# Edge lengths, fills and block tables of a graph network moved off VectorE

**Profile.** The page is one execution under the profiler, slowest core; times in us unless marked ns, Lnnn a source line. Parts: engine busy times, 40 slices in busy tenths (PEclk is TensorE's granted clock), DMA queues, the critical chain, the costliest instruction groups (busy, mean ns, idle before and its releaser), DMA issues.

```text
span 3991.2 us, 107346 instructions
## 1 busy us (share of the span) xinstructions
PE 3446.4 (86%) x29290; PEld 2896.2 (73%) x29291; DVE 3308.7 (83%) x6453; ACT 2902.0 (73%) x3881; POOL 2781.9 (70%) x2702
## 2 busy tenths in 40 slices
PE   3459999999999699999999996888886888878887
PEld 3438888888888577777777776888885777757775
DVE  6789999999999788888888887888876887768876
ACT  2139999999999599999999994555533566646665
POOL 4347777777777477777777765787754777657774
PEclk9989999999999899999999997887777999989999
DMA  6011111111111321111111111111101222222221
GB/s 81 28 14 24 26 24 24 24 24 24 24 24 26 21 29 31 29 31 31 29 31 29 31 30 28 32 32 32 32 19 28 45 44 42 37 35 45 43 41 29
DMA packets 284088, 125.43 MB, mean 31 GB/s; under 512 B 178942, under 2 KB 258770, under 8 KB 284054
## 3 DMA queue, kind: packets, MB, share of 16 engines
q1 hardware_dynamic: 186838, 89.52, 9.7%
q0 software_dynamic: 83104, 29.07, 8.5%
q10 hardware_dynamic: 14112, 6.43, 0.7%
HBM read 123.01 MB, written 1.78 MB: 31 GB/s over the span
## 4 chain that ended last, share of the span: by engine, by line
PE 37%; POOL 23%; issue 21%; DVE 10%; DMA 4%; DVEq 4%; POOLq 0%; ACT 0%; SPq 0%; ACTq 0%
POOL gb L463 17%; PE ps L769 10%; PE ps L785 10%; PE ps L891 6%; POOL gb L453 6%; PE ps L840 2%; PE ps L775 2%; PE ps L683 2%; PE ps L907 2%; DMA eat<-vtab 2%; DMA gb<-table,idx 1%; DVE oht L1428 1%; DVE rest L1038 1%; DVE xt L1158 1%; PE ps L903 1%
## 5 line engine op out<-in xcount | busy, mean ns | idle before, releaser
L463 POOL DMA_INDIRECT gb<-table,idx x1568 | 1618.0, 1032 | 565.1 <-issue 451.3
L453 POOL DMA_INDIRECT gb<-table,idx x1029 | 1077.1, 1047 | 500.2 <-issue 441.7
L769 PE MATMUL ps<-big,oh 128*128 128x290 f32 (+1 forms) x7840 | 1264.9, 308 | 1.7 <-DVE big L1198 1.7
L769 PEld LDWEIGHTS ps<-big,oh 128*128 128x128 f32 x7840 | 1071.3, 191 | 124.6 <-DVE big L1198 2.2
L785 PE MATMUL ps<-w,ht 128*128 128x320 f32 x3136 | 1008.5, 444 | 119.0 <-DVE xt L1158 106.5
L563 ACT ACTIVATE oh<-iota_f,src_n 128x640 fp32r<-128x640 f32 x1372 | 1024.7, 815 | 0.0
L566 ACT ACTIVATE oh<-oh,ones 128x2560 fp32r<-128x2560 f32 (+1 forms) x392 | 849.4, 2167 | 12.8
L785 PEld LDWEIGHTS ps<-w,ht 128*128 128x128 f32 x3136 | 556.5, 191 | 380.5 <-DVE xt L1158 176.4
L1158 DVE TENSOR_TENSOR xt<-ps,gb 128x640 f32<-128x640 f32 x784 | 642.0, 819 | 77.6 <-PE ps L785 25.9
L649 ACT ACTIVATE rest<-rest,dst_f x1220 | 382.9, 389 | 317.7 <-PE ps L907 265.9
L1166 DVE TENSOR_REDUCE msg<-xt 128x80 f32<-128x1280 f32 (+1 forms) x392 | 580.2, 1480 | 0.0
(11 more groups left out here) (226 smaller groups left out, 2897.0 us busy)
## 6 DMA issues: line engine op xcount, KB each, us to landing
gb<-table,idx POOLq DMA_INDIRECT x2597, 2.4
eat<-in_eat SPq DMA_DIRECT2D x196, 192.0 KB, 2.4
eat<-vtab SPq DMA_DIRECT2D x98, 160.0 KB
eat<-vtab SPq DMA_DIRECT2D x49, 288.0 KB
eat<-vtab SPq DMA_DIRECT2D x98, 128.0 KB
rest<-in_edge_attr ACTq DMA_DIRECT2D x98, 64.0 KB, 1.9
idx<-in_src SPq DMA_DIRECT2D x245, 4.0 KB
idx<-in_dst SPq DMA_DIRECT2D x196, 4.0 KB, 1.5
```

Source lines behind the costliest of these rows:

```text
L453: nc.gpsimd.indirect_dma_start(out=(gb if p == 2 else gr)[:, b, t, 0:tabw[p]], out_offset=None, in_=tabs[p], in_offset=bass.IndirectOffset ...
L463: nc.gpsimd.indirect_dma_start(out=gb[:, b, t, 0:tabw[p]], out_offset=None, in_=tabs[p], in_offset=bass.IndirectOffsetOnAxis(ap=idx[:, b, ...
L769: mm = nc.tensor.matmul(out, oh5[:, b, t, c * P:(c + 1) * P], big[:, b, t, 0:W], start=False, stop=False, skip_group_check=True)
```

**Timings so far.**

| what | us |
|---|---|
| median of 3 runs (3992.43 to 4000.93) | 4000.78 |
| span of the profiled execution | 3991.2 |
| VectorE busy over the span | 3308.7 |
| POOL busy over the span | 2781.9 |
| first one-hot step of the segment mean (L1033) | starts at 24.75 |
| last matmul of the segment mean (L746) | starts at 216.93 |
| table stored for the gathers (L330) | starts at 228.07 |
| fourth gather of layer 0 (L463) | starts at 240.05 |
| first product of layer 0 (L1158) | starts at 258.55 |
| cast of dst_i to dst_f (L981) | starts at 10.58 |
| transfer of dst_i, issued at 0.73 | lands after 9.7 |
| two one-hots late in the segment mean (L1038, at 208.54) | 1.30 |

**Reference program.**

```python
edge_index = jnp.stack([src, dst])
# layer 0: segment mean of the edge features over dst
sums = segment_sum(edge_attr_16, dst); counts = segment_sum(ones, dst)
x = layernorm(x + sums / where(counts > 0, counts, 1))
# layer 1: two rounds of an edge-weighted convolution
rhat = edge_vec / (norm(edge_vec, axis=-1, keepdims=True) + 1e-12)   # edge_vec = edge_attr_3
sh1 = rhat * sqrt(3)
w = relu(edge_attr_48 @ w1 + b1) @ w2 + b2        # per edge
msg_s = einsum('ei,eij->ej', x[dst], wa) / 4
msg_v = einsum('ei,eij,ec->ejc', x[dst], wb, sh1) / 4
out = seg_mean(concat([msg_s, msg_v]), src)
# ... batch norm, a second round with its own weights, layernorm
# then an edge network on edge_attr_2 and two graph convolutions
```

**Patch.** The squares of the edge vectors and their sum are made by POOL in 13 portions of three operations during the segment mean, and ScalarE takes the square root after its last part. The group of a source is no longer counted by four comparisons but by a scaling and a rounding. POOL fills eat and ht. The table for single tiles (win) is made at the end of layer 0. The smallest dst is found by a minimum and not by the maximum of a negated copy. Waits are split accordingly.

```diff
...
 EPS = 1e-5
+ROUND = 1.5 * 2.0 ** 23
 DUMP = NP_ - 1
...
         iota_i = xtf.bitcast(I32)
-        rsq = xtf[:, 0:NSUP * T * 3]
+        rq4 = xtf[:, 0:NSUP * T * 3].rearrange("p (s t c) -> p s t c", t=T, c=3)
         iota_f = sb("iota_f", [P, NP_])
...
             nc.gpsimd.iota(pid_i[:, :], [[0, 1]], base=0, channel_multiplier=1).then_inc(s_iota, 1)
+            nc.gpsimd.memset(eat[:, :, :], 0.0).then_inc(s_pad, 1)
+            nc.gpsimd.memset(ht[:, :, :], 1.0).then_inc(s_hfill, 1)
             pool.wait_ge(s_ext, 1)
...
                                         vals[:, r, :, :, D + 1:2 * D + 1], ALU.subtract).then_inc(ea_lo, 1)
+
+            def lengths(k, n):
+                rows = bass.ds(k * 2 * R, n)
+                v = rhat[:, rows, :, :].rearrange("p s t c -> p (s t) c")
+                q = rq4[:, rows, :, :].rearrange("p s t c -> p (s t) c")
+                out = rn[:, rows, :].rearrange("p s t -> p (s t)")
+                nc.gpsimd.tensor_tensor(q, v, v, ALU.mult).then_inc(s_len, 1)
+                pool.wait_ge(s_len, k * 3 + 1)
+                nc.gpsimd.tensor_tensor(out, q[:, :, 0], q[:, :, 1], ALU.add).then_inc(s_len, 1)
+                pool.wait_ge(s_len, k * 3 + 2)
+                nc.gpsimd.tensor_tensor(out, out, q[:, :, 2], ALU.add).then_inc(s_len, 1)
...
                     low_part(i * R + r, r)
+                    if r == 1:
+                        pool.wait_ge(s_rhat, 16)
+                        lengths(i, 2 * R)
             low_part(PAIRS - 1, 0)
+            lengths(PAIRS // R, NSUP % (2 * R))
...
             mid_part(PAIRS - 1, 0)
+            act.wait_ge(s_len, 3 * (PAIRS // R + 1))
+            nc.scalar.activation(rn_root, rn[:, :, :].rearrange("p s t -> p (s t)"), ACT.Sqrt).then_inc(s_lroot, 1)
             node_root()
             node_root()
-            root(rn_root, rn[:, :, :].rearrange("p s t -> p (s t)"))
             act.wait_ge(s_par, 16 * 21)
...
+                if l == 0:
+                    act.wait_ge(s_hfill, 1)
+                    act.wait_ge(s_srct, 1)
                 if l == 1:
...
+            def group_of(out, node):
+
+                link(V.tensor_scalar(out, node, 1.0 / CW, 0.5 / CW - 0.5, ALU.mult, ALU.add))
+                link(V.tensor_scalar(out, out, ROUND, -ROUND, ALU.add, ALU.add))
+
             roots = [1]
...
-            def square_root(v, root, tmp, k):
-
-                dve.wait_ge(s_sqo, k)
+            def square_root(v, root, tmp, k=0):
+
+                if k:
+                    dve.wait_ge(s_sqo, k)
                 link(V.tensor_scalar(tmp, root, 1e-30, None, ALU.max))
...
             link(V.memset(parts[0][:, :, :, 2 * MF + 1:2 * MF + 2].bitcast(F32), 0.0))
-            link(V.memset(eat[:, :, :], 0.0))
             for l in range(2):
...
             link(V.tensor_copy(dst_f[:, :, :], dst_i[:, :, :]))
-            link(V.tensor_scalar(neg_dst[:, :, :], dst_f[:, :, :], -1.0, None, ALU.mult))
-            link(V.tensor_reduce(ext[:, 0, :], dst_f[:, :, :], AX.X, ALU.max))
-            V.tensor_reduce(ext[:, 1, :], neg_dst[:, :, :], AX.X, ALU.max).then_inc(s_ext, 1)
+            V.tensor_reduce(ext[:, 0, :], dst_f[:, :, :], AX.X, ALU.max)
+            link(V.tensor_reduce(ext[:, 1, :], dst_f[:, :, :], AX.X, ALU.min))
+            V.tensor_scalar(ext[:, 1, :], ext[:, 1, :], -1.0, None, ALU.mult).then_inc(s_ext, 1)
+            link(V.tensor_scalar(pid_c[:, :], iota_f[:, 0:NC], float(P), pid_f[:, 0:1], ALU.mult, ALU.add))
...
             link(V.tensor_copy(blk[:, :, :], blk_i[:, :, :]))
             link(V.tensor_reduce(blk2[:, 0, :], blk[:, 0, :].rearrange("p (j b) -> p j b", b=2), AX.X, ALU.max))
             link(V.tensor_reduce(blk2[:, 1, :], blk[:, 1, :].rearrange("p (j b) -> p j b", b=2), AX.X, ALU.min))
-            for bl, table, n in ((blk, win, NSUP), (blk2, win2, PAIRS)):
+            def window_table(bl, table, n):
                 cn, cu, wf = cnt_w[:, 0:n], cum_w[:, 0:n], win_f[:, 0:n]
                 link(V.tensor_tensor(cn, bl[:, 0, :], bl[:, 1, :], ALU.subtract))
                 link(V.tensor_scalar(cn, cn, 1.0, None, ALU.add))
...
                 link(V.tensor_scalar(cu, cu, 1024.0, None, ALU.mult))
                 link(V.tensor_tensor(wf, wf, cu, ALU.add))
                 link(V.tensor_copy(table[:, :], wf))
+
+            window_table(blk2, win2, PAIRS)
             for w in range(2):
                 for h in range(2):
                     dve.sem_inc(oh_ready[w][h], BIAS)
...
             dve.wait_ge(s_src, 16)
             link(V.tensor_copy(src_f[:, :, :], src_i[:, :, :]))
-            link(V.tensor_scalar(src_h[:, :, :], src_f[:, :, :], float(CW), None, ALU.is_ge))
-            for k in range(2, NH):
-                link(V.scalar_tensor_tensor(out=src_h[:, :, :], in0=src_f[:, :, :], scalar=float(k * CW),
-                                            in1=src_h[:, :, :], op0=ALU.is_ge, op1=ALU.add))
+            group_of(src_h[:, :, :], src_f[:, :, :])
             link(V.scalar_tensor_tensor(out=src_v[:, :, :], in0=src_h[:, :, :], scalar=-float(CW),
                                         in1=src_f[:, :, :], op0=ALU.mult, op1=ALU.add))
             link(V.tensor_scalar(src_n[:, :, :], src_v[:, :, :], -1.0, None, ALU.mult))
-
-            link(V.memset(ht[:, :, :], 1.0))
-            link(V.tensor_scalar(pid_c[:, :], iota_f[:, 0:NC], float(P), pid_f[:, 0:1], ALU.mult, ALU.add))
-
-
-            dve.wait_ge(s_idx0, 32)
+            dve.sem_inc(s_srct, 1)
+
             rv = rhat[:, :, :, :].rearrange("p s t c -> p (s t) c")
             rnf = rn[:, :, :].rearrange("p s t -> p (s t)")
-            rq = rsq.rearrange("p (n c) -> p n c", c=3)
-            link(V.tensor_tensor(rq, rv, rv, ALU.mult))
-            V.tensor_reduce(rnf, rq, AX.X, ALU.add).then_inc(s_sqi, 1)
-            square_root(rnf, rn_root, rn_t, 3)
+            dve.wait_ge(s_lroot, 1)
+            square_root(rnf, rn_root, rn_t)
             link(V.tensor_scalar(rnf, rn_root, 1e-12, None, ALU.add))
             link(V.reciprocal(rnf, rnf))
             link(V.tensor_tensor(rv, rv, bc(rnf, 3), ALU.mult))
-            roots[0] += 1
             for l in range(2):
                 p = l
                 W = MF if l == 0 else D
...
                     link(V.tensor_copy(row_f, row_i))
-                    link(V.tensor_scalar(row_h, row_f, float(CW), None, ALU.is_ge))
-                    for k in range(2, NH):
-                        link(V.scalar_tensor_tensor(out=row_h, in0=row_f, scalar=float(k * CW), in1=row_h,
-                                                    op0=ALU.is_ge, op1=ALU.add))
+                    group_of(row_h, row_f)
                     V.scalar_tensor_tensor(out=row_v, in0=row_h, scalar=-float(CW), in1=row_f,
                                            op0=ALU.mult, op1=ALU.add).then_inc(s_rowv, 1)
+                    window_table(blk, win, NSUP)
...
             def edge_network():
+                dve.wait_ge(s_ea2, 16)
                 dve.sem_inc(vp_done, 10)
...
```

More of the change, by code:

```diff
@@ L134, in build @@
         win = sb("win", [P, NSUP], I32)
-        neg_dst = rn
         oh_r = oh5[:, 1, :, :].rearrange("p t n -> p (t n)")[:, 0:2 * SUP]\
@@ L202, in build @@
         s_src = sem("s_src")
-        s_idx0 = sem("s_idx0")
+        s_rhat = sem("s_rhat")
+        s_ea2 = sem("s_ea2")
+        s_len = sem("s_len")
+        s_srct = sem("s_srct")
+        s_hfill = sem("s_hfill")
+        s_lroot = sem("s_lroot")
         s_x = sem("s_x")
@@ L307, in _ @@
             sp.dma_start(src_i[:, :, :], srcv).then_inc(s_src, 16)
-            sp.dma_start(rhat[:, :, :, :].rearrange("p s t c -> p s (t c)"), e3).then_inc(s_idx0, 16)
-            sp.dma_start(ea2[:, :, :, :].rearrange("p s t c -> p s (t c)"), e2).then_inc(s_idx0, 16)
+            sp.dma_start(rhat[:, :, :, :].rearrange("p s t c -> p s (t c)"), e3).then_inc(s_rhat, 16)
+            sp.dma_start(ea2[:, :, :, :].rearrange("p s t c -> p s (t c)"), e2).then_inc(s_ea2, 16)
             sp.dma_start(x[:, :, :], a["x"].rearrange("(q p) f -> p q f", p=P)).then_inc(s_x, 16)
-            sp.wait_ge(s_pad, 1)
+            sp.wait_ge(s_pad, 2)
             sp.dma_start(row_i, a["src_row"]).then_inc(s_row, 16)
```

**Predicted.** The prediction took VectorE's serial set-up and node section, where TensorE waits, as what the change shortens. Its terms, -11.2 - 2 + 3 = -10 us, gave 3990 us, with a range of 3980 to 3999.

**After the run.** Run time stayed within half a per cent, down by 0.32%.

Changed, the kernel takes 3987.12 us, median of 22 runs (3972.49 to 3999.7); before, 3999.06 us, also of 22 (3988.69 to 4015.45). The ratio is 0.9968 with a 95% interval of 0.9959 to 0.9976: 0.32% faster, about 12 us.

What follows compares the result with a forecast made beforehand.

Steps and rivals of the forecast that it cites:

- The node section: Between segment mean and layer 0's first products: comparisons 2.4 us, fills 2.6, squares, sum and root 6.2 saved; together 11.2 us.
- The start of the segment mean: Set-up ahead of the segment mean: single-tile table off the path 2.9 us, negated copy dropped about 0.3; 2 counted of 3.2.
- the fill of eat: Set-up: moving this 1.76 us fill gains little, as dst_i lands near 10.4 us and VectorE reads it at 10.58 already.
- the early steps: Start of the segment mean: these steps wait for edge transfers as well, so of 3.2 us only 2 were counted.
- The lengths on POOL: Segment mean: 39 small POOL operations, 12 us of POOL, slow VectorE by about 4 us, partly off the path; 3 counted.
- What the sum left out: Whole kernel: the predicted sum was -11.2 for the node section, -2 for set-up, +3 for POOL's lengths: -10 us.
- The cheaper grouping of rows: End of layer 0: its saving pays for the single-tile table made there, beside a table store and gathers.
- The rival: Segment mean: 39 POOL operations at 0.85 us hold up TensorE, 33 us less 14 saved, about 4020 us; slower: chance 0.06.

**Why the prediction was right.**

The kernel became 12 us faster, 3987.12 us where 3990 had been predicted and 10 us of gain. The main cause is the one named: the serial work of VectorE between the segment mean and the first product of layer 0. From the copy of x into the table to that product there were 31.07 us and are now 20.07. With the squares, the sum and the square root of the edge lengths put back on this path it takes 26.2 us, with the old comparisons and the fill of ht as well 31.0: 6.2 us are the lengths, 4.8 the grouping and the fill.

**The node section, 11.2 us predicted.** 11.0 measured. Every term was the difference of two starts in the trace of before, on an engine that ran one operation after another, and the gathers did not take the gain back: the fourth is issued ten microseconds ahead of the first product.

**The start of the segment mean, 2 us counted of 3.2.** It starts 2.05 us earlier, 2.5 to 2.8 in four other traces with the changed set-up, and 3.3 in two where only one fill is on POOL. That the fill of eat would gain little on POOL was right, though the wait for the transfer of dst_i, which was to be the reason, is only half of it. With the fill of eat alone on POOL, VectorE does wait 1.23 us for dst_i; with the fill of ht there too, the cast of iota beside them takes 4.64 us instead of 1.83 (2.90 beside one fill), and VectorE reaches dst_i later than before. That the early steps, which wait for edge features, would eat part of the gain held in part. In the trace of the changed kernel the fifth one-hot step starts at 38.42 us, where it started at 38.50, so the whole early start was gone by then; in three other traces with the lengths on POOL 1.1 to 1.2 us of it were left there, in three without them 2.0 to 3.0. Moving one large transfer out of the way changed the mean by 0.3 us.

**The lengths on POOL, 3 us of cost.** The mean takes 190.7 and 190.4 us in two traces with them, 187.3 and 187.6 in two without: 3.1 us. The size came out by luck, as its terms did not. The lengths take POOL 21.8 us where 12 were assumed: the two additions over 64 elements a partition take 0.59 and 0.53 us, as long as the squares over 192, 0.55. The mean loses 0.14 us for each us of POOL and not a third of one. And 3.1 us is their cost at a place of the loop in VectorE's program that the prediction did not foresee; with the loop put back to the place it had before, they cost 1.0 us (192.5 with them, 191.6 without, one trace each). With nearly all made twice the mean took 192.3 us.

**What the sum left out.** The mean did not grow by these 3 us, it shrank by 1.5. The removal of ten operations ahead of its loop moved the loop to another place in VectorE's program. There VectorE's idle time from one pass to the next is 0.44 us instead of 0.33 inside a pair of tiles and 0.98 instead of 1.11 between pairs. Ten tiny fills in front put the loop and these gaps back: the mean then takes 192.5 us instead of 190.7, and without POOL's lengths 191.6 instead of 187.6. Of the changed kernel's 73 pairs of one-hots 2 take over 2.1 us, with the ten fills 14. So the place was worth 1.8 us to the changed kernel. After the first product, which the sum put at nothing, 3.5 us were lost: 0.7 in round 0, within the scatter of the traces, 1.1 at the start of round 1 and 1.8 in it. These stand by chance where the 3 us of the lengths were counted: the trace has -2.05 - 1.5 - 11.0 + 3.5, about -11, for -2 + 3 - 11.2.

**The cheaper grouping of rows was to pay for the late table.** At the end of layer 0 the cheaper grouping saves VectorE 3.1 us, and the table for single tiles costs it 2.9. But the store of vtab (the place of each source in its group) is now issued 3.5 us behind the store of the table and not 6.6, and the table, which the next gathers wait for, lands after 7.1 to 7.5 us in the seven changed traces, where it took 6.5. These are the issues before, and then after:

```profile
1353.21 0.38 SPq L330 DMA_DIRECT2D table<-tab  x1
1359.79 0.36 SPq L350 DMA_DIRECT2D vtab<-acc  x1
```

```profile
1339.36 0.38 SPq L335 DMA_DIRECT2D table<-tab  x1
1342.89 0.36 SPq L355 DMA_DIRECT2D vtab<-acc  x1
```

The start of round 1 comes 1.1 us later, 0.85 of it by this landing. That the two stores disturb each other is read from the landings, and was not tried; a load of eat follows sooner as well, 4.2 us behind the table instead of 7.3. Round 1 itself took 1.7 to 4.8 us longer in all seven changed traces than in the one of before; why stays open.

The rival, 4020 us by POOL operations that each hold up TensorE, did not come about: the 39 operations cost the mean 3.1 us, and POOL still waited 60 us there for ScalarE.

**What to carry to other kernels.**

Where one engine runs a serial section while the others wait, differences of starts in the trace price a change to a microsecond: here 11.0 us for 11.2. Work that fits into another engine's idle time in an earlier stage is worth what it leaves behind there: the lengths freed 6.2 us of the node section and cost the segment mean 3.1. Work handed to POOL is not free for VectorE: look at what runs on VectorE at that moment, as the cast that took 4.64 us instead of 1.83. And a difference in a loop that the edit doesn't touch can come of its place in the program: compare the idle time from one pass to the next before explaining it by the work.

**What the runs showed of the hardware.**

- A loop of the same instructions has other gaps from one pass to the next when ten operations ahead of it are removed: 0.44 instead of 0.33 us in the inner loop, 0.98 instead of 1.11 in the outer, and back again with ten fillers. With it goes the order in which VectorE and POOL start: 0.13 us earlier, a pair of one-hots takes 1.75 us instead of 2.21, and the mean without POOL's lengths 4 us less.
- With only the lengths put back on VectorE, round 0 took 1089.4 us for about 1080, with 0.08 us more of unexplained wait a step. This may be the same thing in another loop; it was not tried.
- A fill of 128x2048 on POOL (1.80 us) holds up a cast of 128x3200 from integers on VectorE by 1.1 us, two by 2.8 us (2.90 and 4.64 us instead of 1.83).
- Of eight traces the edge network, the same work in all, took 580.5 to 594.1 us: a pair of profiles can mislead by 10 us where 22 runs settle 12.
